# Roots as exp of ln beside the third layer's rows, and the first relation layer's sums by key transposed

### Which function is being tuned?

```python
x = layernorm(x + attention(x, src, dst))           # 8 heads
x = layernorm(x + gcn(x, edge_index))
x = layernorm(x + gat(x, edge_index))               # 4 heads, exp and elu
# fourth layer: two relation layers, 10 relations, types by argmax of edge_attr
h = relu(rgcn(x, w_rel1, root1, b1))
x = layernorm(x + rgcn(h, w_rel2, root2, b2))
# rgcn: einsum('nrd,rdo->no', mean over edges of each (dst, relation), w_rel) + x @ root + bias
# layernorm: (x - mean) / sqrt(var + 1e-5)
```

### Which lines change?

1. Beside `gat_rows`, and in the dense groups whose root falls behind the exponential of the edge weights, the inverse root is `exp(-0.5 ln(v + eps))`, both on ScalarE, in place of Sqrt on ScalarE and a reciprocal on VectorE. Table sets of ScalarE are loaded at fixed places.
2. In `gat_rows` the root term is computed transposed, four tiles at a time: one product of 512 columns with the bias added by ScalarE on the way out, in place of four products of 128 columns and four additions on VectorE.
3. In the first relation phase the sum by key comes out transposed. The link matmul is gone: VectorE multiplies a link table, now loaded with its row copied to all 128 partitions, by the last column of the sum before, and adds the tile's own sum; this replaces ScalarE's copy of the sum. The addition of the root term moves from VectorE to GpSimd. Relu gives `hT` directly, and a transpose back gives the rows that are stored.

```diff
 def weights_of_edges(nc, io, W, D, beside, count, scale, logs_after=False):
+    if logs_after:
+        beside.dense.logs_from = places[EXPONENTIAL].start
...
+                until(EXPONENTIAL)
+                act.preload_act_table_set("natural_log_exp_and_others")
                 act.wait_ge(s["shifted"], 2)
                 act.activation(D["scores"][:, :, :], D["scores"][:, :, :], ACT.Exp, scale=scale).then_inc(s["weights_ready"], 1)
+                if not logs_after:
+                    act.preload_act_table_set("sqrt_and_others")
...
 # LastLayers (dense): by_logarithm(g) is 4 * g + 20 >= self.logs_from
+        if (g := self.group(s, 21)) is not None and self.by_logarithm(g):
+            act.activation(self.buf("r4", g)[:, :], self.buf("sd4", g)[:, :], ACT.Exp, scale=-0.5).then_inc(self.S["r4"], 1)
         if (g := self.group(s, 20)) is not None:
+            if self.by_logarithm(g):
+                act.activation(self.buf("sd4", g)[:, :], self.buf("ss4", g)[:, :], ACT.Ln, bias=self.W["eps"][:, :], scale=1.0 / F).then_inc(self.S["sd4"], 1)
+            else:
+                self.root(act, "sd4", "ss4", "r4", g, "eps", 1.0 / F)
...
 # gat_rows, TensorE
-                        nc.tensor.matmul(p_root[v][:, 0:F], x3T[v][:, :], W["root1"][:, :], start=True, stop=True).then_inc(s["root_multiplied"], 1)
+                        nc.tensor.matmul(p_root[j % 2][:, 0:(b - a) * F], W["root1"][:, :], x3T[j % 2][:, 0:b - a, :],
+                                         start=True, stop=True).then_inc(s["root_multiplied"], 1)
 # gat_rows, ScalarE
+                        act.activation(D["R"][:, a:b, :].rearrange("p t f -> p (t f)"), p_root[j % 2][:, 0:(b - a) * F], ACT.Identity,
+                                       bias=W["b_root1"][:, :]).then_inc(s["root_full"], 1)
-                        act.copy(x3T[v][:, :], p_T[v][:, 0:F]).then_inc(s["x3T_full"], 1)
+                        act.copy(x3T[j % 2][:, 0:b - a, :].rearrange("p t f -> p (t f)"), p_T[j % 2][:, 0:(b - a) * F]).then_inc(s["x3T_full"], 1)
-                        norm.deviation(act, t)
+                        norm.logarithm(act, t)
+                    if (t := at(k, 14)) is not None:
+                        norm.exponential(act, t)
 # gat_rows, VectorE
-                        norm.invert(dve, t)
-                        nc.vector.tensor_tensor(plane(D["R"], t, 0, F), p_root[t % 2][:, 0:F], W["b_root1_rows"][:, :], ALU.add).then_inc(s["root_full"], 1)
...
 # TileLoads.load, first relation phase (spread)
+            sp.dma_start(self.link_[n][:, 0:count, :].rearrange("p t e -> p (t e)"), row_vector(marks)).then_inc(self.s[f"tables_loaded{n}"], 16)
 # relation_rows, hidden: GpSimd
+                            pool.tensor_tensor(pre[v][:, :], whole[v][:, :], root[u][:, :], ALU.add).then_inc(s["pre_full"], 1)
 # TensorE
+                            nc.tensor.matmul(p_sum[:, 0:F], joined[v][:, :], loads.same(t), start=True, stop=True).then_inc(s["summed"], 1)
-                            last = nc.tensor.matmul(p_sum[:, 0:F], loads.link(t), whole[1 - v][:, :], start=False, stop=True)
-                        nc.tensor.transpose(p_hT[:, 0:F], plane(D["R"], t, 0, F), W["ident"][:, :]).then_inc(s["h_transposed"], 1)
+                        nc.tensor.transpose(p_h[:, 0:F], hT[v][:, :], W["ident"][:, :]).then_inc(s["h_transposed"], 1)
 # ScalarE
-                        act.activation(plane(D["R"], t, 0, F), pre[v][:, :], ACT.Relu).then_inc(s["h_full"], 1)
+                        act.activation(hT[v][:, :], pre[v][:, :], ACT.Relu).then_inc(s["hT_full"], 1)
-                        act.copy(hT[v][:, :], p_hT[:, 0:F]).then_inc(s["hT_full"], 1)
+                        act.copy(plane(D["R"], t, 0, F), p_h[:, 0:F]).then_inc(s["h_full"], 1)
 # VectorE
-                            nc.vector.tensor_tensor(pre[v][:, :], whole[v][:, :], root[u][:, :], ALU.add).then_inc(s["pre_full"], 1)
+                                nc.vector.scalar_tensor_tensor(out=whole[v][:, :], in0=loads.link(t), scalar=whole[1 - v][:, F - 1:F], in1=p,
+                                                               op0=ALU.mult, op1=ALU.add).then_inc(s["whole_full"], 1)
```

More of the change, by code:

```diff
@@ L177, in weight_memory @@
                         ("root1", [F, F]), ("root2c", [F, F]), ("b_W1", [F, 2]), ("b_root1", [F, 1]),
-                        ("bsc", [F, F]), ("b2c", [F, F]), ("b4c", [F, F]), ("one", [F, 1]), ("b_root1_rows", [F, F]),
+                        ("bsc", [F, F]), ("b2c", [F, F]), ("b4c", [F, F]), ("one", [F, 1]),
                         ("Wq", [F, F]), ("Wkv", [F, 2, F]), ("bqk", [F, 2, F]), ("bv", [F, F]), ("Wgat_src", [F, F + GAT_HEADS]), ("w_dst", [F, GAT_HEADS])):
@@ L420, in __init__, with by_logarithm @@
         self.biased = mem.sem("d_y4_biased")
+        self.logs_from = self.SLOTS
+    def by_logarithm(self, g):
+        return 4 * g + 20 >= self.logs_from
     def sp(self, sp, s):
@@ L449, in act @@
     def act(self, act, s):
-        if (g := self.group(s, 20)) is not None:
-            self.root(act, "sd4", "ss4", "r4", g, "eps", 1.0 / F)
+        if (g := self.group(s, 21)) is not None and self.by_logarithm(g):
+            self.made(act, "sd4", g)
+            self.made(act, "r4", g, 1)
+            self.left(act, "r4", "o", g)
+            act.activation(self.buf("r4", g)[:, :], self.buf("sd4", g)[:, :], ACT.Exp, scale=-0.5).then_inc(self.S["r4"], 1)
+        if (g := self.group(s, 20)) is not None:
+            if self.by_logarithm(g):
+                self.made(act, "ss4", g)
+                self.left(act, "sd4", "r4", g)
+                act.activation(self.buf("sd4", g)[:, :], self.buf("ss4", g)[:, :], ACT.Ln, bias=self.W["eps"][:, :], scale=1.0 / F).then_inc(self.S["sd4"], 1)
+            else:
+                self.root(act, "sd4", "ss4", "r4", g, "eps", 1.0 / F)
         if (g := self.group(s, 18)) is not None:
@@ L463, in dve @@
     def dve(self, dve, s):
-        if (g := self.group(s, 21)) is not None:
+        if (g := self.group(s, 21)) is not None and not self.by_logarithm(g):
             self.inverse(dve, "r4", "sd4", "o", g)
@@ L521, in prepare @@
             (W["bv"][:, :], row_vector(io["L0_gnn_bv"].rearrange("h d -> (h d)"))),
-            (W["b_root1_rows"][:, :], row_vector(io["L3_gnn_b1"])),
             (W["root1"][:, :], io["L3_gnn_root1"]), (W["root2c"][:, :], io["L3_gnn_root2"]),
@@ L914, in attention_messages, with weights_of_edges @@
         got_d.stages += 1
-def weights_of_edges(nc, io, W, D, beside, count, scale):
+def weights_of_edges(nc, io, W, D, beside, count, scale, logs_after=False):
     P = BLOCK * HEADS
     STEPS = 25
+    EXPONENTIAL = 23
     places = beside.take(STEPS, count)
+    if logs_after:
+        beside.dense.logs_from = places[EXPONENTIAL].start
     with Phase(nc) as m:
@@ L1054, in _ @@
                 until = on(lambda i: beside.dense.act(act, i))
-                until(23)
+                until(EXPONENTIAL)
+                act.preload_act_table_set("natural_log_exp_and_others")
                 act.wait_ge(s["shifted"], 2)
                 act.activation(D["scores"][:, :, :], D["scores"][:, :, :], ACT.Exp, scale=scale).then_inc(s["weights_ready"], 1)
+                if not logs_after:
+                    act.preload_act_table_set("sqrt_and_others")
                 until(STEPS)
@@ L1067, with __init__ @@
     NAMES = " ".join(f"tables_loaded{n}" for n in range(LOADS)) + " link_cleared"
-    def __init__(self, nc, m, io, s, used, backwards=False):
-        self.io, self.s, self.used, self.backwards = io, s, used, backwards
+    def __init__(self, nc, m, io, s, used, backwards=False, spread=False):
+        self.io, self.s, self.used, self.backwards, self.spread = io, s, used, backwards, spread
         self.same_ = [m.sb(f"same{n}", [F, UNROLL, F]) for n in range(LOADS)]
@@ L1084, in load @@
         n, tiles, count = j % LOADS, self.first(j), tiles_in(j)
-        if j < LOADS:
+        if j < LOADS and not self.spread:
             sp.wait_ge(self.s["link_cleared"], n + 1)
@@ L1088, in load @@
         sp.dma_start(self.same_[n][:, 0:count, :], self.io["same"][:, tiles:tiles + count, :]).then_inc(self.s[f"tables_loaded{n}"], 16)
-        sp.dma_start(self.link_[n][self.slot:self.slot + 1, 0:count, :].rearrange("p t e -> p (t e)"),
-                     self.marks[tiles:tiles + count, :].rearrange("(a t) e -> a (t e)", a=1)).then_inc(self.s[f"tables_loaded{n}"], 16)
+        if self.spread:
+            marks = self.marks[tiles:tiles + count, :].rearrange("t e -> (t e)")
+            sp.dma_start(self.link_[n][:, 0:count, :].rearrange("p t e -> p (t e)"), row_vector(marks)).then_inc(self.s[f"tables_loaded{n}"], 16)
+        else:
+            sp.dma_start(self.link_[n][self.slot:self.slot + 1, 0:count, :].rearrange("p t e -> p (t e)"),
+                         self.marks[tiles:tiles + count, :].rearrange("(a t) e -> a (t e)", a=1)).then_inc(self.s[f"tables_loaded{n}"], 16)
     def step(self, sp, k):
```

(119 more changed lines are left out.)

### What did one profiled run look like?

How to read it: one execution, slowest core, us unless ns; L and a number is a source line. 1 busy time by engine, 2 the same in 40 slices (tenths; PEclk the granted TensorE clock), 3 DMA queues, 4 the chain that set the end, 5 groups by cost and what they waited for, 6 DMA issues and landing times. The chain is left out here.

```text
span 2352.0 us, 50423 instructions
## 1 busy us (share of the span) xinstructions
PE 2027.5 (86%) x12267; PEld 1577.1 (67%) x12267; DVE 1857.5 (79%) x6252; ACT 1516.9 (64%) x4936; POOL 1332.7 (57%) x1631
## 2 busy tenths in 40 slices
PE   4999999999677759997888996577779999799995
PEld 4887888888555549995666995456546666455553
DVE  4777999999679858886775776588868888698885
ACT  2778777777578857775666884577734444355553
POOL 2555888886233345545875771322156656478886
PEclk9999999999889969999999998999889999899997
DMA  6776888877544445656775554344343333222221
GB/s 133 226 236 219 268 263 265 263 260 241 161 136 145 144 134 176 186 165 197 245 235 175 187 188 133 112 138 156 131 124 88 85 87 88 66 57 63 66 66 37
DMA packets 289328, 372.96 MB, mean 159 GB/s; under 512 B 58598, under 2 KB 142321, under 8 KB 289044
## 3 DMA queue, kind: packets, MB, share of 16 engines
q1 hardware_dynamic: 251426, 319.08, 42.7%
q0 software_dynamic: 25088, 50.17, 7.5%
q10 hardware_dynamic: 12530, 0.50, 0.4%
HBM read 165.12 MB, written 205.75 MB: 158 GB/s over the span
## 5 line engine op out<-in xcount | busy, mean ns | idle before, releaser
L2004 DVE SCALAR_TENSOR_TENSOR phase_added<-phase_p_w,relation,phase_added 128x128 f32<-128x128 f32 x1176 | 337.9, 344 | 10.5 <-PE phase_p_w L1918 7.8
L1918 PE MATMUL phase_p_w<-w_rel,phase_rowsT 128*128 128x512 f32 (+1 forms) x588 | 254.2, 525 | 0.4 <-ACT phase_rowsT L1970 0.4
L482 POOL TENSOR_TENSOR phase_o<-phase_y,phase_r 128x512 f32<-128x512 f32 x98 | 105.6, 1078 | 244.1 <-DVE phase_r L288 243.2
L1918 PE MATMUL phase_p_w<-w_rel2c,phase_rowsT 128*128 128x512 f32 (+1 forms) x588 | 239.5, 526 | 0.4 <-ACT phase_rowsT L1970 0.4
L262 ACT ACTIVATE phase_sq<-phase_y 128x512 f32<-128x512 f32 x294 | 181.6, 632 | 67.5 <-DVE phase_y L395 64.0
L813 POOL DMA_INDIRECT phase_rows<-H,src_row x196 | 191.7, 978 | 56.3 <-issue 37.9
L813 POOL DMA_INDIRECT phase_rows<-X,src_row x196 | 187.2, 955 | 60.5 <-PE phase_p_T L1603 36.1
L325 PEld LDWEIGHTS phase_p_h<-W2c,phase_g 128*128 128x128 f32 x1568 | 198.1, 203 | 33.9 <-issue 33.9
L325 PE MATMUL phase_p_h<-W2c,phase_g 128*128 128x128 f32 x1568 | 204.7, 287 | 14.3 <-DVE phase_y L386 14.3
L332 PE MATMUL phase_p_g<-phase_x1T,W 128*128 128x512 f32 x392 | 204.8, 604 | 1.9 <-PEq L703 1.3
L408 POOL TENSOR_TENSOR phase_x<-phase_y,phase_r 128x512 f32<-128x512 f32 x98 | 104.5, 1067 | 175.8 <-DVE phase_r L288 174.9
(11 more groups left out here) (268 smaller groups left out, 6431.4 us busy)
## 6 DMA issues: line engine op xcount, KB each, us to landing
H<-phase_h SPq DMA_DIRECT2D x196, 256.0 KB, 3.0
X<-phase_x SPq DMA_DIRECT2D x196, 256.0 KB, 3.8
phase_same<-same_keys SPq DMA_DIRECT2D x168, 256.0 KB
phase_xT<-in_x_columns SPq DMA_DIRECT2D x98, 256.0 KB, 3.7
Z<-phase_x SPq DMA_DIRECT2D x98, 256.0 KB, 2.5
phase_x<-X SPq DMA_DIRECT2D x98, 256.0 KB
out<-phase_o SPq DMA_DIRECT2D x98, 256.0 KB
H<-R SPq DMA_DIRECT2D x48, 256.0 KB, 2.5
```

What stands on the lines that cost most here:

```text
L1918: nc.tensor.matmul(p_w[(PARTS * (t % UNROLL) + n) % BANKS][:, 0:b - a, :], rowsT[v][:, :], w[:, a:b, :], start=True, stop=True).then_inc(s ...
L2004: nc.vector.scalar_tensor_tensor(out=added[v][r % 2][:, :], in0=p_w[(PARTS * (t % UNROLL) + n) % BANKS][:, r % RG, :], scalar=plane(D["rel ...
```

### How long did it take before?

| | |
|---|---|
| time, median of 3 runs | 2356.27 us (2355.0 to 2358.4) |
| time of the profiled execution | 2354.13 us |
| its span | 2352.0 us |
| busy in the span | PE 86%, PEld 67%, DVE 79%, ACT 64%, POOL 57% |

### What did the forecast say?

It took VectorE and ScalarE to bound the third layer's phase and TensorE the first relation phase; gains of 38 and 17 us, 55 in sum, less 2 for fill and start, gave 2303 us, range 2280 to 2330.

### Did it help?

New time over old: 1.0518, so slower.

The change made the kernel slower: 2477.23 us (2476.37 to 2477.74, 4 runs) against 2355.64 us on the same chips, ratio 1.0518, 95% interval 1.05 to 1.0536. The prediction of 2303 us, range 2280 to 2330, has the wrong sign.

What follows compares the result with a forecast made beforehand.

Steps and rivals of the forecast that it cites:

- The third layer's phase: Phase of the third layer's rows: table loads, root additions and reciprocals go, up to 57 us from VectorE; 38 us counted.
- The relation phase: First relation phase: link matmul goes, about 0.25 us a tile; pace falls from 3.03 to about 2.85, 17 us over 98 tiles.
- The strongest way to the other side: Third layer's phase stays bound by round trips, GpSimd's extra addition slows VectorE, relation phase slower: 2364 us; chance of slower 0.03.
- The rest: Elsewhere in the kernel: nothing expected to change; wider link load called small beside a DMA share of 0.31.

### Why was the prediction wrong?

The main cause: in the first relation phase the change moved the instruction that empties the PSUM bank of the sum by key from ScalarE to VectorE, and from the step in which the sum is made to the step after. There it stands behind four sums that wait for TensorE's product of that same step, while by the program's semaphores TensorE may not write the next sum, nor go on to the second product, before that bank has been read. TensorE and VectorE then took turns. A step of the phase went from 3.04 to 4.62 us, its products from 295.1 to 446.4 us. With that one instruction issued one step earlier, all else unchanged, the kernel took 2304.8 us instead of 2477.23. With it left in its step but put ahead of the four sums, the kernel took 2329.24 us: it is the late step and the place behind the four sums together that cost the most.

**The third layer's phase, forecast to gain 38 us: nearly right, though the 38 was not added up.** With the old relation phase kept, its instructions unchanged though it then adds the transposed root term as if it were not transposed, the kernel gained 35.5 us (2358.43 to 2322.98). The roots as exp of ln alone gave 28.9 of them: they removed 46 table loads of 1283 ns in 200 us, 59 us of ScalarE, and 4.2 us of reciprocals, and VectorE's wait for the root fell from 27.5 to 6.4 us. The transposed root term, which took 24.9 us of additions from VectorE, added only 6.6, and with it that wait rose again to 13.8 us. The forecast had 57 us of VectorE's work and waiting as the most, and chose 38 below it without a sum that gives it; that it came so near is in part luck.

The Trainium skill, page "ScalarE: Activation LUTs", section "What ACT_TABLE_LOAD costs", gives about 1283 ns for the load and about 1380 ns more for a drain, 2.66 us a switch. The trace of the kernel before agrees on the load and shows no such drain:

```profile
1566.73 0.25 ACT L1762 COPY phase_x3T<-phase_p_T 128x128 f32<-128x128 f32 x1
1567.00 1.28 ACT L1182 ACT_TABLE_LOAD   x1
1568.29 0.30 ACT L1182 ACTIVATE phase_norm_dev<-phase_norm_moments_kept,eps 128x4 f32<-128x4 f32 x1
```

A copy ended at 1566.98, the load began at 1567.00, and the next activation at 1568.29, 1.31 us in all.

**The relation phase, forecast to fall from 3.03 to 2.85 us a tile, 17 us in all: wrong, and the step that failed.** The forecast added up work and slack: TensorE always busy, so take away the link product; VectorE idle 0.41 us a tile, so give it the fused addition. Both amounts were near. Once the carried total was issued a step earlier the step measured 2.82 us, 0.22 less than before where the forecast took 0.18 (and estimated 0.25 for the link product), with TensorE busy 100 and VectorE 92.90 of 100 us, and the new phase was worth 18 us in the medians (2322.98 to 2304.8; 15 by the ratios to the kernel before, 21 in the profiled runs' products). What the forecast put at nothing was who frees the bank, and when: that cost 1.57 us of TensorE's waiting in every step. In the kernel before, ScalarE's copy freed it in the step of the sum itself, and ScalarE was done with what stands ahead of the copy: it waited 0.64 us for the sum. One step in its trace:

```profile
1849.57 1.02 PE L1918 MATMUL phase_p_w<-w_rel,phase_rowsT 128*128 128x512 f32 x2
1849.77 0.27 ACT L1975 COPY phase_whole<-phase_p_sum 128x128 f32<-128x128 f32 x1 [0.63 <-PE phase_p_sum L1936]
...
1852.17 0.39 PE L1934 MATMUL phase_p_sum<-phase_joined,phase_same 128*128 128x128 f32 x2
...
1852.61 1.02 PE L1918 MATMUL phase_p_w<-w_rel,phase_rowsT 128*128 128x512 f32 x2
1852.81 0.27 ACT L1975 COPY phase_whole<-phase_p_sum 128x128 f32<-128x128 f32 x1 [0.64 <-PE phase_p_sum L1936]
```

The copy came right behind the sum and the bank was free 2.1 us before TensorE needed it. The changed kernel frees it on VectorE a step later, at 1854.90 by its timeline, and TensorE had been standing for it since 1853.48. The program alone shows this: the new wait on `summed` is on the engine that also runs `add_relations(k, 0, 4)`, the first four relation sums, ahead of it; the carried total took the place of the old root addition, which ran four steps behind the tile's first, where the copy that it replaces ran three behind; there is one `p_sum`; and TensorE's wait on `whole_full` stands between two products.

The Trainium skill, page "Perfetto Trace Analysis", section "Matmuls", says that independent groups of matmuls should go round several PSUM banks, so that emptying one overlaps the next group. The trace agrees that one bank emptied late stops TensorE (1.57 us a step). A second place for the sum was not tried. The phase's PSUM arrays already number eight, but the sum fills 128 of its array's 512 columns, so a second place beside it was open too. Emptying the one earlier was enough. The Trainium skill, page "PSUM — Partial Sum Buffer", section "Specifications (TRN2)", gives eight banks per partition; no run here tests that number.

**The strongest way to the other side, told as 2364 us: too mild and by another mechanism.** It had VectorE keep its whole wait of 0.41 us a tile, with the third layer's phase gaining nothing. That wait grew to 1.95 us a tile, since TensorE itself stood waiting behind VectorE's additions. Contention between GpSimd and VectorE, its reason, does not show: the relation sums take 344 and 347 ns before and after, with one more GpSimd addition a tile.

**The rest.** That nothing else would change held within 4 us: the pause between the two relation phases grew by 3.0 us and the second phase by 0.9. The 3.0 us belong to the new relation phase, though which of its parts makes them was not tested: the pause is 20.8 to 21.0 us in every kernel that has that phase and 17.8 to 18.3 us in those with the old one. The chance of 0.95 for faster was far too high for a forecast that never followed one step of the relation phase from engine to engine.

A rival reading was tested as well: relu's wait for the transpose back was the largest in the new phase, 3.3 us a step. With four buffers of relu's result in place of two, which took that wait away, one run of the kernel took 2473.63 us, 3.6 us less: the wait cost next to nothing.

### What carries over to other kernels?

When work moves to another engine, busy time and slack do not give its price. Follow one step: which buffer does the moved instruction free, in which step, what stands ahead of it in its new engine's order, and does any of that wait for the engine that wants the buffer? If so, the two engines can end up taking turns, and the lag is the first thing to try: issue the consumer in the step that produces its input, here one number, worth 172 us. The largest wait in a profile may belong to an engine with slack; look for the wait of the engine that was never idle before.

### What did the runs show of the hardware?

The engine that a profile names as the releaser can be the wrong one where an instruction waits for several. With the carried total moved to the head of VectorE's step, the weight load of the sum by key was put down to GpSimd (43.0 us over 52 tiles), and the cure was on VectorE: that one instruction issued a step earlier. In the same run the busy share hid the wait: TensorE counted as busy for 99.05 of 100 us at 3.08 us a step, and for 100 of 100 at 2.82 us a step with the cure. And a switch of ScalarE's table cost 1.31 us in the trace, the load and little else.
